# Indirect DMAs of node rows on 128 instead of 125 partitions in a graph network

## The diff under test

The index tiles `idx_t`, `idx_end` and `idx_first` and the tile `R` get 128 partitions; the names used elsewhere stay as views of the first 125. The 25 takings of each pass, the 25 scatters ahead of each pass and the 25 fetches of the setup's search now name all 128 partitions on the SBUF side and for the indices. The three phantom rows fetch row 0 (index 0) in the takings and the search, and carry an index out of bounds in the scatters, where `bounds_check` with `oob_is_err=False` drops them. The index tiles are set by three memsets at the start of the setup, and a fourth, on VectorE's chain after the flags, clears columns 128 to 192 of partitions 96 to 128 of `TT`, from which the scatters read.

```diff
--- before.py
+++ after.py
@@ -131,7 +131,8 @@
         scratch = [sb(f"scratch{i}", [128, NT, D]) for i in range(3)]
         tmp, SK = [t[0:NP] for t in scratch[0:2]], scratch[2][0:NP]
         TT = sb("TT", [128, NT, 256])
-        R = sb("R", [NP, NT, 128])
+        R_all = sb("R", [128, NT, 128])
+        R = R_all[0:NP]
         R3 = R[:, :, 0:64]
         xT_all = sb("xT", [128, NT, NP])
         xT = xT_all[0:65]
@@ -141,13 +142,16 @@
         has = sb("has", [NP, NT])
         dinv = sb("dinv", [NP, NT])
         st1 = [sb(f"st{i}", [NP, NT]) for i in range(4)]
-        idx_end = sb("idx_end", [NP, NT], i32)
-        idx_first = sb("idx_first", [NP, NT], i32)
+        idx_end_all = sb("idx_end", [128, NT], i32)
+        idx_end = idx_end_all[0:NP]
+        idx_first_all = sb("idx_first", [128, NT], i32)
+        idx_first = idx_first_all[0:NP]
 
         idx_cross = sb("idx_cross", [2, 3], i32)
         cross_end = sb("cross_end", [2, 1])
         cross_row = sb("cross_row", [2, 64])
-        idx_t = sb("idx_t", [NP, NT], i32)
+        idx_t_all = sb("idx_t", [128, NT], i32)
+        idx_t = idx_t_all[0:NP]
         midd = sb("midd", [64, 2], i32)
         cross = sb("cross", [64, 1])
         crossb = sb("crossb", [64, 1])
@@ -964,16 +968,16 @@
             pool.wait_ge(sem("row_merged"), 16 * rows_merged(kind))
             for q in range(P):
                 for t in range(NT)[tiles(q)]:
-                    pool.indirect_dma_start(out=R[:, t, :], out_offset=None, in_=ends[:, :],
-                                            in_offset=on_axis0(idx_end[:, t:t + 1])) \
+                    pool.indirect_dma_start(out=R_all[:, t, :], out_offset=None, in_=ends[:, :],
+                                            in_offset=on_axis0(idx_end_all[:, t:t + 1])) \
                         .then_inc(sem(f"taken{q}"), 16)
 
         def scatter_pool(pool, kind):
 
             for t in range(NT):
                 pool.wait_ge(sem("tabled"), NT * order(kind) + t + 1)
-                pool.indirect_dma_start(out=spread[:, :], out_offset=on_axis0(idx_first[:, t:t + 1]),
-                                        in_=TT[0:NP, t, 128:192], in_offset=None,
+                pool.indirect_dma_start(out=spread[:, :], out_offset=on_axis0(idx_first_all[:, t:t + 1]),
+                                        in_=TT[:, t, 128:192], in_offset=None,
                                         bounds_check=EP - 1, oob_is_err=False) \
                     .then_inc(sem(f"{kind}_spread"), 16)
 
@@ -1270,6 +1274,7 @@
         heads = SK[:, :, :].rearrange("p t c -> p (t c)")[:, 0:TILES]
         less = R[:, :, :].rearrange("p t c -> p (t c)")
         rows_i = R[:, :, :].bitcast(i32)
+        rows_all = R_all[:, :, :].bitcast(i32)
         fbuf = rows[0:G, 3072:4096].bitcast(bf16)
 
         def load_inputs(act):
@@ -1344,8 +1349,8 @@
         def setup_pool(pool):
             pool.wait_ge(sem("tile_index"), 1)
             for t in range(NT):
-                pool.indirect_dma_start(out=rows_i[:, t, :], out_offset=None, in_=a["dst_rows"][:, :],
-                                        in_offset=on_axis0(idx_t[:, t:t + 1])).then_inc(sem("rows_in"), 16)
+                pool.indirect_dma_start(out=rows_all[:, t, :], out_offset=None, in_=a["dst_rows"][:, :],
+                                        in_offset=on_axis0(idx_t_all[:, t:t + 1])).then_inc(sem("rows_in"), 16)
             pool.wait_ge(sem("ends_in"), 16)
             pool.indirect_dma_start(out=cross_end[:, :], out_offset=None, in_=starts_d[0:N + 1].unsqueeze(1),
                                     in_offset=on_axis0(idx_cross[:, 1:2])).then_inc(sem("cross_end"), 16)
@@ -1378,6 +1383,9 @@
             for s in (ex[U - 1], num[U - 1], den[U - 1]):
                 dve.memset(s[:, :], 0.0)
             dve.memset(mg[:, :], 0.0)
+            dve.memset(idx_t_all[:, :], 0)
+            dve.memset(idx_end_all[:, :], 0)
+            dve.memset(idx_first_all[:, :], int(OOB))
             dve.memset(ones[:, :], 1.0)
             c(dve.memset(bcol, 1.0e7))
             dve.sem_inc(sem("bounds_cleared"), 1)
@@ -1427,6 +1435,7 @@
                 c(dve.tensor_tensor(same, nxt[:, W * k:W * k + W], cur[:, W * k:W * k + W], ALU.is_equal))
                 c(dve.tensor_scalar(f[:, W:2 * W], same, -1.0, BIG, ALU.add, ALU.mult))
             dve.sem_inc(sem("flags_made"), 1)
+            c(dve.memset(TT[96:128, :, 128:192], 0.0))
             dve.sem_inc(sem("gat1_features"), P)
             c(dve.tensor_tensor(cross[:, :], midd[:, 0:1], midd[:, 1:2], ALU.is_equal))
             c(dve.tensor_scalar(crossb[:, :], cross[:, :], -1.0, BIG, ALU.add, ALU.mult))
```

## What the kernel has to compute

```python
edge_index = jnp.stack([src, dst])       # N = 3125 nodes, E = 103125 edges sorted by dst, D = 64
x = _layernorm(x + _L0_gnn_ref(edge_index, x, ...))                # gat1, gat2
x = _layernorm(x + _L1_gnn_ref(x, edge_index, edge_attr_32, ...))  # tc1, tc2
x = _layernorm(x + _L2_gnn_ref(src, dst, x, edge_attr_3, ...))     # pt
x = _layernorm(x + _L3_gnn_ref(x, edge_index))                     # gc1, gc2
return x

# the core of tc1, as an example of the five softmax layers
q, k, v, e = x @ wq + bq, x @ wk + bk, x @ wv + bv, edge_attr @ we
ke = k[src] + e
score = jnp.sum(q[dst] * ke, axis=-1) / jnp.sqrt(64)
smax = jax.ops.segment_max(score, dst, num_segments=n_nodes)
a = jnp.exp(score - smax[dst])
alpha = a / jax.ops.segment_sum(a, dst, num_segments=n_nodes)[dst]
out = jax.ops.segment_sum(alpha[:, None] * (v[src] + e), dst, num_segments=n_nodes) + x @ ws + bs
```

## Where the time went without the edit

| | |
|---|---|
| median of 3 runs | 6926.4 us (6919.0 to 6935.0) |
| the profiled execution's own time | 6944.49 us |
| its span | 6942.7 us |
| mean granted TensorE clock | 0.793 |
| PE busy | 4899.8 us (71%) |
| DVE busy | 4980.4 us (72%) |
| ACT busy | 2630.0 us (38%) |
| POOL busy | 4397.2 us (63%), 4380 instructions |
| of that, the passes' gathers (L643, x4080) | 4040.5 us |

### Profiler output for the unedited kernel

One profiled execution on the slowest core, in us unless ns is written; L12 is line 12 of the kernel. 1 busy time (PEld: TensorE's weight loads), 2 busy tenths in 40 slices (PEclk: granted clock), 3 DMA queues, 4 the chain that ended last, 5 costly groups with the idle time before them and its releaser, 6 DMA issues. The chain is left out here.

```text
span 6942.7 us, 102855 instructions
## 1 busy us (share of the span) xinstructions
PE 4899.8 (71%) x23586; PEld 3574.8 (51%) x23586; DVE 4980.4 (72%) x8418; ACT 2630.0 (38%) x4400; POOL 4397.2 (63%) x4380
## 2 busy tenths in 40 slices
PE   1687787855877877647777765777775677777588
PEld 1566666644666666524444443444443445445355
DVE  4666666655666666559998884999997588889711
ACT  0455555533555555423333332333332233333200
POOL 4776666637766666447777757777775677777500
PEclk9676767656667676659999986999997688888799
DMA  6555555525555555337777654777774577767666
GB/s 208 138 140 139 138 138 139 133 65 124 134 138 137 139 138 135 88 71 178 179 178 176 171 148 107 179 181 180 180 180 114 119 190 186 189 184 189 168 219 214
DMA packets 1552747, 1067.66 MB, mean 154 GB/s; under 512 B 756152, under 2 KB 1370159, under 8 KB 1552544
## 3 DMA queue, kind: packets, MB, share of 16 engines
q1 hardware_dynamic: 846236, 486.00, 25.8%
q0 software_dynamic: 149392, 282.88, 18.3%
q10 hardware_dynamic: 556916, 296.64, 14.4%
HBM read 686.42 MB, written 463.03 MB: 166 GB/s over the span
## 5 line engine op out<-in xcount | busy, mean ns | idle before, releaser
L643 POOL DMA_INDIRECT rows<-table,ix x4080 | 4040.5, 990 | 1622.1 <-issue 1218.5
L716 PE MATMUL ps<-cst,den 128*128 128x128 f32 x1224 | 380.8, 331 | 837.4 <-DVE num L868 740.4
L889 ACT ACTIVATE arg<-dl 128x512 f32<-128x512 f32 x510 | 321.4, 630 | 1584.3 <-DVE dl L834 1094.9
L668 PEld LDWEIGHTS ps<-cst,rows 128*128 128x128 f32 x4896 | 675.7, 205 | 460.3 <-issue 460.3
L906 ACT ACTIVATE rows<-ps 128x512 f32<-128x512 f32 x1020 | 606.7, 595 | 798.7 <-PE ps L717 791.4
L793 DVE TENSOR_TENSOR_SCAN ex<-fl,ex,ps 128x512 f32<-128x512 bf16 x510 | 647.2, 1269 | 236.6 <-PE ps L677 236.5
L713 PE MATMUL ps<-cst,den 128*128 128x128 f32 x1632 | 467.7, 381 | 428.9 <-ACT rows L906 291.6
L668 PE MATMUL ps<-cst,rows 128*128 128x128 f32 x4896 | 743.0, 297 | 0.0
L716 PEld LDWEIGHTS ps<-cst,den 128*128 128x128 f32 x1224 | 195.3, 160 | 1048.6 <-issue 922.4
L713 PEld LDWEIGHTS ps<-cst,den 128*128 128x128 f32 x1632 | 363.1, 270 | 610.5 <-issue 344.7
L717 PE MATMUL ps<-cst,num 128*128 128x128 f32 x2040 | 655.5, 333 | 0.0
(11 more groups left out here) (272 smaller groups left out, 9264.8 us busy)
## 6 DMA issues: line engine op xcount, KB each, us to landing
ends<-rows ACTq DMA_DIRECT2D x1020, 256.0 KB
fl<-flags SPq DMA_DIRECT2D x1020, 128.0 KB
xd<-spread SPq DMA_DIRECT2D x1020, 128.0 KB
counts<-M SPq DMA_DIRECT2D x610, 200.0 KB
rows<-table,ix POOLq DMA_INDIRECT x4080
TT<-counts SPq DMA_DIRECT2D x12, 3200.0 KB, 11.5
rows<-counts SPq DMA_DIRECT2D x12, 3200.0 KB, 11.2
spread<-arg SPq DMA_DIRECT2D x51, 512.0 KB, 11.2
```

The source lines that it names most:

```text
L643: pool.indirect_dma_start(out=Gt[s][:, j, h, :], out_offset=None, in_=table[:, :], in_offset=on_axis0(ix[s][:, k:k + 1])) \
L668: last = pe.matmul(cols, rows, ident, start=False, stop=(j == J - 1))
L716: pe.transpose(out[:, i, :, 1, :], part, ident)
```

## Expected

Most of the span was taken to be five edge passes whose gathers GpSimd issues, so only exposed instructions outside them count. The terms 11 + 5 + 9 = 25 us gave 6901 us, range 6880 to 6920.

## On the chip

The edit saved 0.58% of the run time.

| | before | after |
|---|---|---|
| median of the comparison, 7 runs each | 6935.0 us (6918.1 to 6945.0) | 6895.4 us (6877.1 to 6907.9) |
| profiled execution: its own time | 6944.49 us | 6895.42 us |
| its span | 6942.7 us | 6893.6 us |
| mean granted TensorE clock | 0.793 | 0.797 |
| POOL busy | 4397.2 us | 4326.5 us |

The ratio is 0.9942, interval 0.9925 to 0.9960: 40 us faster, with an interval of 28 to 52. Seven runs of one kernel spread over about 30 us, nearly as much as the effect, so the durations inside the traces say more than a single time.

What follows compares the result with a forecast made beforehand.

Steps and rivals of the forecast that it cites:

- The forecast sum of 25 us: Exposed savings of 11 us after tc1, 5 before the first pass and 9 at four other pass ends.
- 67 us of GpSimd work in all: All 275 changed instructions: each should fall by about 0.25 us, 67 us of GpSimd work, most of it hidden.
- Fifty instructions in a row after tc1, 11 us: After tc1, 25 takings and 25 scatters run almost without a gap: 12.5 us saved, counted as 11.
- that of scatters for tables: After tc1, tables of the last part may hold some scatters, so 11 us is counted instead of 12.5.
- Before the first pass, 5 us: The 25 scatters before the first pass run together: 6 us, less about 1 for new memsets on VectorE.
- Nine takings at each of four other pass ends, 2.3 us each: At the four pass ends other than tc1, only the first part's nine takings count: 2.3 us each, 9 in all.
- The last scatters give nothing at three starts: At three other pass starts the crossing row waited for something else, so the last scatters there save nothing.
- The search gives nothing: In the setup, the search's rows land while VectorE still prepares other things, so its faster fetches count nothing.
- Its reason: For takings and scatters on 125 partitions: the odd partition count costs about 0.25 us per instruction.
- The feared slowdown: Memset holds first features; earlier starts shift transfers and clock in long passes, costing 0.6% there: 6945 us; chance 0.05 slower.
- the held features: In the setup, the memset of part of the table tile delays the first features; no separate size given.

## Looking back

### Why the time fell by about what was forecast

**The cause of the gain.** An indirect DMA over 125 partitions costs GpSimd 1.21 us and one over 128 costs 0.94, measured side by side from the same source in one kernel (the changed one with fetches of 128, 127 and nine smaller counts added to its setup). In the changed kernel the takings fell from 1234 to 960 ns and the scatters from 1210 to 992. Where these stand in the open, between the passes, the time falls. The pieces between passes are the start up to the first row of the crossing node, each stretch from the first taking after a pass to the crossing node's row of the next, and the stretch from pt's first taking to the end. They sum to 1011.3 and 1014.8 us in two profiles of the kernel before and to 988.2 and 984.2 in two of the kernel after. That is 23 us by the first pair and 27 by the means (1013.1 and 986.2). With neither takings nor scatters changed (only the search, the tiles and the memsets) the sum is 1011.7. With the takings alone it is 999.4 and with the scatters alone 1000.5, which is 11.9 and 10.8 less than the first 1011.3.

**The forecast sum of 25 us** was about right for these pieces, in part by luck: a term that failed was made up by gains that the forecast had put at nothing. (Its 67 us of GpSimd work in all is a slip, as 275 times 0.25 us is 69; 70.7 were measured, and nothing hangs on it.) Term by term:

- *Fifty instructions in a row after tc1, 11 us.* Measured 10.0 and 10.2. They got shorter by 11.7; the first profile of the changed kernel has 2.2 us of waiting before the crossing row, where there was 0.3, so the last 1.9 was lost to a wait. The forecast had allowed for 1.5 us of loss, but for another wait, that of scatters for tables.
- *Before the first pass, 5 us.* Measured 4.3: the run from the first scatter to the crossing row went from 37.6 to 32.2 us, and its start moved 1.1 us later. That is two things: with the memset of 1.39 us on VectorE's chain and the search still on 125 partitions, the first scatter started 2.0 us later (127.49 instead of 125.53), and with the search on 128 as well 0.9 or 1.1 (126.38, 126.59).
- *Nine takings at each of four other pass ends, 2.3 us each.* The step held at two ends, after tc2 and pt, and failed at the other two, after gat1 and gat2. After tc2 VectorE starts on the nodes 15.5 us after the first taking in the kernel before (5334.32 to 5349.79) and 12.4 after it in the changed one (5298.47 to 5310.89), where its wait ends with the takings:

```profile
5349.79 3.75 DVE L1141 RECIPROCAL H<-R 125x576 f32<-125x576 f32 x1 [24.84 <-DMA R<-ends,idx_end]
```

```profile
5310.89 3.75 DVE L1145 RECIPROCAL H<-R 125x576 f32<-125x576 f32 x1 [20.94 <-DMA R<-ends,idx_end]
```

  That is 3.0 us rather than 2.3, as the landing fell too, from a median of 3.3 us to 2.5. The whole piece after tc2 went from 114.5 to 110.9 us, and with the takings alone to 112.2. The piece from pt's takings to the end went from 377.2 and 380.1 to 374.7 and 370.9, with the takings alone to 373.0. After gat1 and gat2 the tail of the multilayer perceptron keeps VectorE from the nodes. After gat1 it starts on them at 1500.20, after 4.80 us of waiting that ended with a transfer to `dist`, with the ninth taking issued at 1479.23 and a landing of 3.3 us; after gat2 it starts at 2942.87, with the ninth taking issued at 2900.89. These takings were hidden: VectorE's wait for takings, 95.4 us in all before and 81.6 after, has no part after gat1 or gat2. The piece after gat1 is 116.8 and 118.5 before and 117.2 and 117.0 after. After gat2 VectorE starts on the nodes 54.1 and 52.6 us after the first taking in two profiles of before and 52.7 in both of the changed kernel.
- *The last scatters give nothing at three starts.* This failed after gat2: the piece is 160.6 and 161.0 us instead of 163.8 and 162.8, though its takings are hidden. With only the scatters changed it is 161.5, so 1.3 to 2.3 us came through; with only the takings changed it is 161.4 as well, and what shortened it there is not shown. With only the scatters changed the pieces after gat1 and tc2 are 118.5 and 113.8, beside 116.8 and 118.5, and 114.5 and 114.3, so nothing or at most 0.7 came through.
- *The search gives nothing.* With the search alone on 128 partitions the kernel is at 0.9996 of before (0.9983 to 1.0010), though its 25 fetches fell from 1226 to 951 ns each. Inside the setup it was worth about 1 us: the first scatter starts at 126.4 to 126.6 us in the kernels with the faster search and at 127.4 to 127.5 in those with the memsets and without it.

**Its reason was only half right.** The forecast called 125 an awkward count because it is odd. Fetches on eleven counts, added to the setup of one kernel, say otherwise: 124 takes 1.29 us, 125 1.21, 126 0.98, 120 0.98, 63 0.97 and 127 2.55. What parts the slow from the quick is the number of rows for each engine, if the count is divided by its largest divisor up to 16: 7 rows for 63, 8 for 128 and 120, 9 for 126, 25 for 125, 31 for 124, 127 for 127. An estimate from the two ends, 0.94 us at 8 rows and 2.55 at 127, is 0.0135 us for each further row, which would make 1.17 us at 25 rows and 1.25 at 31; measured are 1.21 and 1.29. The Trainium skill, DMA: Bandwidth & Descriptors, section "Why a DMA increments its semaphore by 16 and not by 1", states that a DMA uses the largest number of engines up to 16 that divides the slowest dimension of both its sides, so that 127 partitions use one; it names an exception for some direct copies, and those here are indirect. The durations here follow that rule, and 127 partitions landed in 11.4 us where 120 took 2.5; no view used here counts the engines themselves, so that they are five for 125 is inferred from the rule. What can be counted is packets: 32 for a fetch on 120 partitions, 80 on 125, 272 on 127.

**The feared slowdown did not come.** The memset and the faster search together delayed the first features by about 1 us, and no piece or pass is slower in the changed kernel by a clear amount. Its price of 6945 us was more than was worked out: 0.6% of the passes' 5931 us is 36 us, which on top of 6901 makes 6937, and the held features had no number.

**What stays open: the median fell by more than the pieces.** Two comparisons gave 0.9942 (0.9925 to 0.9960) and 0.9950 (0.9931 to 0.9968), about 40 and 35 us (the medians of the second differ by 31), against 23 to 27 between passes; the first interval begins at 28, and the second, 22 to 48, covers the 23 to 27. The rest, about 8 to 17 us if it is real, would have to lie in the passes. There the profiles show a spread that follows TensorE's clock: the two transformer passes took 1114 us at a granted clock of 0.93, 1104 to 1109 at 0.94, 1089 to 1097 at 0.95 and 1087 at 0.96. A fall of the clock inside pass tc2 of the changed kernel, in windows of 5 us (window, length, busy us of PE, PEld, DVE, ACT, POOL, granted clock as a share of 2.4 GHz, DMA share, GB/s):

```profile
4613.90:4618.90 5.00, 5.00 (x22) 2.66 (x21) 5.00 (x10) 1.09 (x2) 3.78 (x5) 1.00 0.47 135
4618.90:4623.90 5.00, 2.24 (x16) 1.90 (x16) 4.32 (x10) 2.38 (x4) 3.02 (x4) 0.86 0.83 212
4623.90:4628.90 5.00, 5.00 (x13) 2.37 (x11) 5.00 (x10) 1.19 (x2) 3.83 (x4) 0.50 0.26 76
4628.90:4633.90 5.00, 5.00 (x13) 2.68 (x13) 0.94 (x2) 1.78 (x3) 3.77 (x4) 0.50 0.89 236
4633.90:4638.90 5.00, 2.78 (x14) 2.19 (x13) 2.52 (x6) 0.00 (x0) 3.78 (x4) 0.78 0.53 147
```

TensorE had been alternating between fully and less than half busy windows at 2.4 GHz; in the window with 2.24 us of matmuls the clock begins to fall, then it stands at 1.2 GHz for over 10 us. The half-empty windows before it had 2.28 and 2.32 us of matmuls at 2.4 GHz, so these rows do not show what set off the fall. VectorE does 0.94 us of work in the fourth window. The same program differs in how often this happens: pass tc1 of the changed kernel took 1086.6 us in one profile and 1096.6 in another, and the kernel in which neither takings nor scatters were changed had the shortest passes of all, 5897.6 us in sum, beside 5931.4 and 5922.7 before and 5905.4 and 5913.1 after. So the 26.0 us that the passes gave in the first pair of profiles cannot be booked to the change. The times of all executions go with the clock as well: in the second comparison 27 executions of the kernel before average 6930.2 us at a mean clock of 0.7944 and seven of the changed kernel 6900.2 at 0.7963. Among the 27 a straight line gives 5 us less for each 0.001 of clock, so by an estimate from these numbers the clock accounts for 9 or 10 of those 30 us, and some 20 to 21 are left, near what the pieces gave. Whether the higher clock is chance or comes with the earlier starts stays open: with the takings or the scatters alone the ratio is 0.9968 each, 22 us, also more than the 12 and 11 in the pieces, though within their intervals (12 to 32 and 9 to 36), at mean clocks of 0.7957 and 0.7961.

### What to carry to other kernels

Give an indirect DMA a partition count with a large divisor up to 16, padding with phantom rows whose index is valid for reads and out of bounds for writes: here a fetch of 512-byte rows cost 1.21 us on 125 partitions, 0.94 on 128 and 2.55 on 127. Count such a saving only where the instruction stands in the open; of the 71 us that GpSimd was less busy, 23 to 27 us shortened the pieces between the passes. When the spread from run to run is as large as the effect, cut the traces at the same events and compare the pieces, and take a second profile of the same program before a difference in unchanged code is believed.

### What the runs showed of the hardware that was not expected

- GpSimd's time for an indirect fetch of 512-byte rows is not monotonic in the partitions: 2.55 us at 127, 1.29 at 124, 1.21 at 125, 0.98 at 126 and 120, 0.94 at 128 and 112, 0.89 at 32. Against 128 rows, a quarter of them saves 0.05 us, and one row fewer costs 1.6.
- The scatters of 256-byte rows made 16 packets more each on 125 partitions than on 128, and the takings of 512-byte rows 48 more; GpSimd's time rose by 218 and 274 ns.
- In a pass of 102 equal steps the granted TensorE clock fell from 2.4 to 1.2 GHz now and then: in pass tc2 of the changed kernel two stretches of 50 us, at a mean clock of 0.83, did 160 and 164 matmuls, where the others inside the pass did 184 to 191 at 0.93 to 1.00.
